# The last stage of a one-core attention and expert kernel: who adds the fourth pick, and who adds the normed sums to x

## The chip, the cores and the metric

The kernel runs on one core of one Trainium2 chip. Its time is the device time of one execution in microseconds (us). The median of three executions of the kernel before is 880.84 us (880.16 to 884.67). The profile comes from a separate profiled execution, which took 880.86 us.

A core has four engines that compute: TensorE (PE in the profile; PEld are its weight loads), VectorE (DVE), ScalarE (ACT) and GpSimd (POOL). SyncE (SP) here only issues transfers. Each engine runs its own list of instructions in order, and the lists meet through semaphores. A name with q behind it (SPq, POOLq) is an engine's sequencer, which handles waits, branches and the issue of transfers.

## The reference

The input x is 16 sequences of 512 tokens with 128 numbers each. There are two layers, each added to x after a layer norm:

```python
x = x + _layernorm(_L0_attn_ref(_layernorm(x), W1, b1, w2, b2, Wc, bc))   # attention
x = x + _layernorm(_L0_ffn_ref(_layernorm(x), keys, w1, b1, w2, b2, rw, rb))   # 16 experts
# in _L0_ffn_ref:
topv, topi = jax.lax.top_k(logits, TOP_K)             # TOP_K = 4 of 16 experts per token
w = jax.nn.softmax(topv, axis=-1)
hidden = gelu(einsum('blef' of x, w1) + b1)
exp_out = einsum(hidden, w2) + b2
sel = jnp.take_along_axis(exp_out, topi[..., None], axis=2)
fused = jnp.sum(w[..., None] * sel, axis=2)           # four rows per token are added
```

The last stage computes the `sum` of four weighted expert rows per token, the second layer's norm of that sum, and its addition to x.

## The kernel before, in words

The tokens are worked in NB = 16 batches of 512. A batch is held as [128 partitions, BT = 4 tokens, 128 numbers], so one batch of `X` or `R` is 128x512 float32, 256 KB. The attention layer comes first, batch by batch. It also routes the tokens, and GpSimd sends the routed rows to a table in device memory. A loop over tiles of 256 rows then computes the experts (TensorE, ScalarE, VectorE), and GpSimd sends the weighted results back to `expert_out` (L581). `R` then already holds the part of the sum that comes from the bias b2.

The last stage is what the change touches. For each batch b:

- SyncE loads the batch's *picks*: four rows per token, 1 MB, from `expert_out` (L539). There are eleven pick buffers (parts of `rows_all`, `outs`, `spare` and of the weight tiles `W1S` and `W2S`). So batches 11 to 15 wait until the buffer's first user has read it: `summed`, and `fourth_v` or `fourth_pool` where another engine also reads it.
- TensorE adds picks by multiplying them with the identity matrix into one of four PSUM buffers (L1116, `psS[b % 4]`), and signals `summed`. It adds four picks in batches 2 and 3 and three picks elsewhere. From batch 4 it first waits for `z_ready` of the batch four earlier, which frees the PSUM buffer.
- The fourth pick is added to `R` by VectorE in batches 0 and 1 (L1535) and by GpSimd in batches 4 to 15 (`add_fourth`, L607).
- VectorE adds the PSUM sum to `R` (L1545, `z_ready`) and takes statistics of the four tokens (L1548).
- Batches are normed in groups: `NORM_GROUPS = ((0, 4), (4, 4), (8, 4), (12, 3), (15, 1))`. Behind a group's last statistics VectorE runs `norm_steps` (L113 to L143): 15 small operations on 128x16, 128x12 or 128x4, most of which wait for the one before. They give scale and shift.
- ScalarE norms `R` in place, token by token, four operations a batch (L867, `zn_ready`).
- GpSimd adds the normed `R` to `X` (`add_x`, L612, `added`).
- SyncE stores `X` to the output, one 256 KB transfer a batch (L542), and waits until all have landed (`stored`). All engines meet at the end of the block (L467).

The order on each engine is the order of the code. Nothing schedules it.

Of the kernel before, what the change touches and what calls it, by code (L numbers as in the profile page):

```python
# [5 lines left out]
ALU = mybir.AluOpType  # L6
# [10 lines left out]
NB, T = 16, 512  # L17
TOKENS = NB * T
BT = T // P
# [3 lines left out]
E, K = 16, 4  # L23
# [41 lines left out]


FOURTH_V = (0, 1)
FOURTH_POOL = tuple(range(4, NB))


class Signal:
# [74 lines left out]
def build(nc, x, W1, b1, w2, b2, Wc, bc, keys, fw1, fb1, fw2, fb2, rw, rb, out):  # L146
# [7 lines left out]
    with ExitStack() as ctx:  # L154
# [6 lines left out]
        def sem(name):  # L161
            return ctx.enter_context(nc.semaphore(name))
# [12 lines left out]
        with ExitStack() as work:  # L175
# [245 lines left out]
            picks_in = [sem(f"picks_in{i}") for i in range(len(picks))]  # L421
            summed = sem("summed")
            fourth_v = sem("fourth_v")
            fourth_pool = sem("fourth_pool")
            z_ready = sem("z_ready")
            z_steps = sem("z_steps")
            ln4_ready = sem("ln4_ready")
            zn_ready = sem("zn_ready")
            added = sem("added")
            stored = sem("stored")  # L430
            expert_tiles = expert_out[:, :].rearrange("(j p k) d -> p j k d", p=P, k=K)
            TSTEPS = 3
# [34 lines left out]
            with nc.Block() as block:  # L467
                @block.sync
                def _(sp):
                    def load_x(q):  # L470
                        at = slice(X_CUTS[q], X_CUTS[q + 1])
                        sp.dma_start(X[:, at, :], x_tiles[:, at, :]).then_inc(x_in[q], 16)

                    load_x(0)
                    load_x(1)
                    for m in range(GROUPS):
                        e = slice(2 * m, 2 * m + 2)
                        sp.dma_start(raw1[:, e].rearrange("p e (c d) -> p e c d", c=FC), w1_src[:, e]).then_inc(raw_in[m], 16)
                        sp.dma_start(raw2[:, e], w2_src[:, e, :]).then_inc(raw_in[m], 16)
                        if m == 3:  # L480
                            load_x(2)
                    load_x(3)
                    load_x(4)

                    def load(n, h, q):
                        sp.wait_ge(turned.sem, turned.free(n, GROUP))
                        sp.wait_ge(match_ready.sem, match_ready.free(n, GROUP))
                        at = sp.value_load(tile_tab[0:1, 1, bass.ds(n, 1)], min_val=0, max_val=E * REGION)
                        sp.dma_start(rows2[q][:], dispatch[bass.ds(at, SLOTS), :].rearrange("(h p) w -> p h w", p=P))\
                          .then_inc(rows_in[q], 16)  # L490

                    def pad(at):
                        sp.dma_start(dispatch[bass.ds(at, SLOTS), :].rearrange("(h p) w -> p h w", p=P), blank[:])\
                          .then_inc(padded, 16)

                    sp.wait_ge(tab_ready, 1)
                    for b in range(FULL_AT[0] + 1):
                        landed(sp, b)
                    at_turn = full_tiles(FULL_AT[0]) // TURN
                    for k in range(TURN):  # L500
                        load(*tile(0, k))
                    sp.wait_ge(pads_at, 1)
                    pad(E * REGION)
                    for e in range(E):
                        load(*tile(1 + e // TURN, e % TURN))
                        pad(sp.value_load(pad_at[0:1, e:e + 1], min_val=e * REGION, max_val=e * REGION + TOKENS))
                    with sp.Fori(1 + E // TURN, at_turn) as t:
                        for k in range(TURN):
                            load(*tile(t, k))
                    for b in FULL_AT[1:]:  # L510
                        landed(sp, b)
                        if b == FULL_AT[-1]:
                            break
                        for k in range(TURN):
                            load(*tile(at_turn, k))
                        at_turn += 1
                        assert at_turn * TURN <= full_tiles(b)
                    sp.wait_ge(padded, 16 * (E + 1))
                    with sp.Fori(at_turn, TILES // TURN) as t:
                        for k in range(TURN):  # L520
                            load(*tile(t, k))


                    sp.wait_ge(groups_set, 1)
                    used = sp.value_load(all_groups[0:1, 0:1], min_val=TOKENS * K // SLOTS // GROUP, max_val=TILES // GROUP)
                    for q in range(GROUP):
                        sp.wait_ge(returned[q], used * 32)
                    for b in range(NB):
                        if b == EARLY:
                            sp.wait_ge(up_psum.sem, up_psum.done(TILES - 1, 1))  # L530
                        elif b == EARLY + 4:
                            sp.wait_ge(down_psum.sem, down_psum.done(TILES - 1))
                        elif b >= len(picks):
                            sp.wait_ge(summed, b - len(picks) + 1)
                            if b - len(picks) in FOURTH_V:
                                sp.wait_ge(fourth_v, FOURTH_V.index(b - len(picks)) + 1)
                            if b - len(picks) in FOURTH_POOL:
                                sp.wait_ge(fourth_pool, FOURTH_POOL.index(b - len(picks)) + 1)
                        sp.dma_start(picks[picks_of(b)], expert_tiles[:, b * BT:(b + 1) * BT]).then_inc(picks_in[picks_of(b)], 16)  # L539
                    for b in range(NB):  # L540
                        sp.wait_ge(added, b + 1)
                        sp.dma_start(out_tiles[:, b * BT:(b + 1) * BT, :], X[:, b * BT:(b + 1) * BT, :]).then_inc(stored, 16)  # L542
                    sp.wait_ge(stored, 16 * NB)

                @block.gpsimd
                def _(pool):
# [54 lines left out]
                        for k in range(TURN):  # L601
                            send(*tile(t, k))

                    def add_fourth(b):
                        picked_up(pool, b)
                        at = slice(b * BT, (b + 1) * BT)
                        pool.tensor_tensor(R[:, at, :], R[:, at, :], picks[picks_of(b)][:, :, K - 1, :], ALU.add).then_inc(fourth_pool, 1)  # L607

                    def add_x(b):
                        pool.wait_ge(zn_ready, b + 1)  # L610
                        at = slice(b * BT, (b + 1) * BT)
                        pool.tensor_tensor(X[:, at, :], X[:, at, :], R[:, at, :], ALU.add).then_inc(added, 1)  # L612

                    pool.wait_ge(b2_ready, NB)
                    for b in range(4, 8):
                        add_fourth(b)
                    for b in range(4):
                        add_x(b)
                        add_fourth(b + 8)
                    for b in range(4, 8):  # L620
                        add_fourth(b + 8)
                        add_x(b)
                    for b in range(8, NB):
                        add_x(b)
                    for q in range(GROUP):
                        pool.wait_ge(returned[q], 32 * (TILES // GROUP))

# [244 lines left out]
                def _(pe):  # L872
# [237 lines left out]
                    for b in range(NB):  # L1110
                        picked_up(pe, b)
                        if b >= 4:
                            pe.wait_ge(z_ready, b - 3)
                        parts = K - 1 if b in FOURTH_V or b in FOURTH_POOL else K
                        for k in range(parts):
                            ins = pe.matmul(psS[b % 4], ident[:], picks[picks_of(b)][:, :, k, :], start=(k == 0), stop=(k == parts - 1))  # L1116
                        ins.then_inc(summed, 1)
# [2 lines left out]
                def _(v):  # L1120
# [405 lines left out]
                    for k in range(TURN):  # L1526
                        if k + 2 < TURN:
                            head(*tile(LAST, k + 2))
                        split_and_choose(*tile(LAST, k))

                    v.wait_ge(b2_ready, NB)
                    for n, b in enumerate(FOURTH_V):
                        at = slice(b * BT, (b + 1) * BT)
                        picked_up(v, b)
                        v.tensor_tensor(R[:, at, :], R[:, at, :], picks[picks_of(b)][:, :, K - 1, :], ALU.add).then_inc(fourth_v, 1)  # L1535
                    c = Chain(z_steps, 0, 0)
                    for g, (b0, count) in enumerate(NORM_GROUPS):
                        for b in range(b0, b0 + count):
                            at = slice(b * BT, (b + 1) * BT)
                            if b in FOURTH_V:  # L1540
                                v.wait_ge(fourth_v, FOURTH_V.index(b) + 1)
                            if b in FOURTH_POOL:
                                v.wait_ge(fourth_pool, FOURTH_POOL.index(b) + 1)
                            v.wait_ge(summed, b + 1)
                            v.tensor_tensor(R[:, at, :], psS[b % 4], R[:, at, :], ALU.add).then_inc(z_ready, 1)  # L1545
                            v.wait_ge(z_ready, b + 1)
                            for t in range(BT):
                                ins = v.bn_stats(zstats[:, (b - b0) * BT + t, :], R[:, b * BT + t, :])  # L1548
                        ins.then_inc(c.sem, c.step())
                        n = count * BT  # L1550
                        if g >= 2:
                            v.wait_ge(zn_ready, sum(NORM_GROUPS[g - 2]))
                        norm_steps(v, c, zstats[:, 0:n], ln4[g % 2][:, 0, 0:n], ln4[g % 2][:, 1, 0:n], zscr[:, :, 0:n], ln4_ready,
                                   nmr2[:, b0 * BT:b0 * BT + n])

# [26 lines left out]
```

## Time and profile before

| | value |
|---|---|
| median of three runs | 880.84 us |
| profiled execution | 880.86 us, of which the span is 879.1 us |
| share of the span busy: PE, DVE, ACT, POOL | 84%, 83%, 69%, 68% |
| last expert matmuls; first matmul of the last stage | about 802 us |
| last operation of TensorE, VectorE, ScalarE, GpSimd | 850.6, 867.0, 868.7, 870.0 us |
| last store issued; branch behind its landing | 870.0; 872.3 us |
| end of the span | 879.1 us |

The span runs from the first instruction to the last. The profiled execution is 1.76 us longer than its span (880.86 less 879.1). Times in rows are counted from the span's start. "Idle before" is how long an engine did nothing before an operation, and the name behind the arrow is what ended it. The granted clock is the share of TensorE's full 2.4 GHz that it was given.

### The profile page before, as it was taken

The page shows a single profiled execution, that of the slowest core. Times are in us where ns is not written, and L with a number is a line of the kernel's source. Part 1 is how long each engine was busy: PE and PEld are TensorE (multiplying, and loading weights), DVE is VectorE, ACT ScalarE, POOL GpSimd, SP SyncE. Part 2 cuts the span into 40 slices and gives each one's busy share as a digit, 9 for nine tenths or more (in the row PEclk, how much of TensorE's full clock was granted, in tenths as well). Part 3 has the DMA queues.
Part 4 walks back from the last instruction along what each step waited for, and adds up shares of the span by engine and source line. Part 5 has one row for each costly group of instructions (what it writes and reads, how often), then busy time and mean ns, then how long its engine had stood idle before and what let it go on. Part 6 is the DMA issues. An engine that isn't in the chain of part 4 may idle for free.

```text
span 879.1 us, 27064 instructions
## 1 busy us (share of the span) xinstructions
PE 739.8 (84%) x6997; PEld 573.1 (65%) x6998; DVE 730.2 (83%) x2515; ACT 602.3 (69%) x1507; POOL 594.7 (68%) x593
## 2 busy tenths in 40 slices
PE   4788888888888644999999999999999999988950
PEld 2555455545554432888888888888888898875420
DVE  5468898888888864989898999998999999985994
ACT  5655565555645431988988898888889898882252
POOL 2005777777777777777777777777777766664762
PEclk9678998899889755999999999999999999999985
DMA  9901111111111113443333323333333322257932
GB/s 274 310 3 41 58 58 58 62 57 58 59 58 62 55 57 101 141 144 123 99 97 95 98 95 96 99 96 95 99 96 96 100 89 77 73 175 264 384 95 72
DMA packets 92379, 93.83 MB, mean 107 GB/s; under 512 B 13074, under 2 KB 72059, under 8 KB 92329
## 3 DMA queue, kind: packets, MB, share of 16 engines
q1 hardware_dynamic: 74080, 57.31, 22.1%
q0 software_dynamic: 17568, 35.77, 11.1%
q8 instruction: 16, 0.26, 0.1%
q10 hardware_dynamic: 680, 0.22, 0.1%
q14 instruction: 35, 0.28, 0.1%
HBM read 50.87 MB, written 44.45 MB: 108 GB/s over the span
## 4 chain that ended last, share of the span: by engine, by line
PE 50%; DVE 22%; issue 11%; ACT 9%; POOL 3%; DMA 3%; ACTq 1%; DVEq 0%; SPq 0%; POOLq 0%
PE bank L943 6%; PE psU L1062 6%; PE psU L1064 5%; PE psU L1063 5%; PE bank L1078 5%; PE bank L1080 5%; PE bank L1082 5%; PE bank L1046 3%; POOL expert_out L581 3%; PE bank L968 2%; DMA expert_out<-xproj,back 2%; DVE outs L1251 2%; ACT outs L725 2%; DVE hT L1492 2%; ACT xT L819 2%
## 5 line engine op out<-in xcount | busy, mean ns | idle before, releaser
L581 POOL DMA_INDIRECT expert_out<-xproj,back x288 | 300.2, 1042 | 103.4 <-issue 79.4
L573 POOL DMA_INDIRECT dispatch<-rows_all,place x256 | 254.2, 993 | 99.3 <-issue 76.8
L1078 PE MATMUL bank<-W2S,hT 128*128 x1152 | 158.6, 219 | 4.9 <-issue 2.1
L1062 PE MATMUL psU<-xT,W1S 128*128 128x256 f16 x576 | 158.5, 275 | 4.1 <-issue 1.2
L1080 PE MATMUL bank<-W2S,hT 128*128 x1152 | 158.8, 219 | 0.0
L1082 PE MATMUL bank<-W2S,wctx 128*128 x1152 | 158.3, 219 | 0.0
L1063 PE MATMUL psU<-xT,W1S 128*128 128x256 f16 x576 | 157.8, 274 | 0.0
L1064 PE MATMUL psU<-xT,W1S 128*128 128x256 f16 x576 | 157.7, 274 | 0.0
L819 ACT ACTIVATE xn<-psU,b1T,unscale 128x256 f32<-128x256 f32 x288 | 139.7, 564 | 25.4 <-DVE wctx L1494 10.4
L819 ACT ACTIVATE xT<-psU,b1T,unscale 128x256 f32<-128x256 f32 x288 | 139.6, 564 | 16.8 <-issue 7.5
L1494 DVE SCALAR_TENSOR_TENSOR wctx<-xn,scales,hT 128x512 f16<-128x512 f32 x144 | 108.3, 752 | 5.1
L1494 DVE SCALAR_TENSOR_TENSOR wctx<-xT,scales,hT 128x512 f16<-128x512 f32 x144 | 108.2, 752 | 5.1
L1078 PEld LDWEIGHTS bank<-W2S,hT 128*128 128x128 f16 x1152 | 88.7, 98 | 17.6 <-issue 11.1
L835 ACT ACTIVATE xproj<-bank,meta 128x128 f32<-128x128 f32 x288 | 91.6, 380 | 5.8 <-PE bank L1082 5.8
L1082 PEld LDWEIGHTS bank<-W2S,wctx 128*128 128x128 f16 x1152 | 88.5, 98 | 0.0
L1080 PEld LDWEIGHTS bank<-W2S,hT 128*128 128x128 f16 x1152 | 85.2, 98 | 0.6
L1492 DVE TENSOR_SCALAR hT<-xn,scales 128x512 f16<-128x512 f32 x144 | 76.9, 534 | 7.2 <-ACT xn L819 3.7
L827 ACT ACTIVATE xT<-bank 128x256 f32<-128x256 f32 x144 | 57.9, 402 | 21.2 <-PE bank L1046 20.1
L1062 PEld LDWEIGHTS psU<-xT,W1S 128*128 x576 | 56.1, 97 | 25.0 <-issue 11.4
L1492 DVE TENSOR_SCALAR hT<-xT,scales 128x512 f16<-128x512 f32 x144 | 69.7, 484 | 2.8 <-PE bank L1082 2.6
L1046 PE MATMUL bank<-ident,rows 128*128 128x128 f16 x576 | 56.4, 221 | 17.9 <-issue 10.6
L1064 PEld LDWEIGHTS psU<-xT,W1S 128*128 x576 | 56.6, 98 | 7.5
(283 smaller groups left out, 1344.2 us busy)
## 6 DMA issues: line engine op xcount, KB each, us to landing
rows<-dispatch SPq DMA_DIRECT2D x144, 144.0 KB
W1S<-expert_out SPq DMA_DIRECT2D x6, 1024.0 KB, 13.0
expert_out<-xproj,back POOLq DMA_INDIRECT x288
W1S<-in_L_ffn_w_dram SPq DMA_DIRECT2D x8, 512.0 KB, 7.6
W2S<-in_L_ffn_w_dram SPq DMA_DIRECT2D x8, 512.0 KB, 8.7
dispatch<-rows_all,place POOLq DMA_INDIRECT x256, 2.3
W2S<-expert_out SPq DMA_DIRECT2D x4, 1024.0 KB, 14.6
out_dram<-X SPq DMA_DIRECT2D x16, 256.0 KB, 2.3
```

What stands on the lines that cost most here:

```text
L573: pool.indirect_dma_start(dispatch[:, :], bass.IndirectOffsetOnAxis(ap=place[u][:, j * K + k:j * K + k + 1], axis=0), rows[u][:, j, :], No ...
L581: pool.indirect_dma_start(expert_out[:, :], bass.IndirectOffsetOnAxis(ap=back[q][:, s:s + 1], axis=0), y[q][:, s, :], None, bounds_check=l ...
L819: ins = act.activation(act_h[u][:, cc, :], psU[u][:, cc, :], ACT.Gelu, bias=b1T[:, bass.ds(e * FC + cc, 1)], scale=unscale[:, 0:1])
L835: ins = act.activation(y[q][:, s, :], psY[s][:, 0:D], ACT.Copy, scale=meta[q][:, 2 * s + 1:2 * s + 2])
L1062: pe.matmul(psU[u][:, cc, :], wh, hi, start=True, stop=False)
L1063: pe.matmul(psU[u][:, cc, :], wh, lo, start=False, stop=False)
L1064: ins = pe.matmul(psU[u][:, cc, :], wl, hi, start=False, stop=True)
L1078: pe.matmul(psY[s][:, 0:D], h_hi[u][:, cc, rows_of[s]], wh, start=(cc == 0), stop=False)
L1080: pe.matmul(psY[s][:, 0:D], h_hi[u][:, cc, rows_of[s]], wl, start=False, stop=False)
L1082: ins = pe.matmul(psY[s][:, 0:D], h_lo[u][:, cc, rows_of[s]], wh, start=False, stop=(cc == FC - 1))
L1492: v.tensor_scalar(h_hi[u][:, s, :], act_h[u][:, s, :], scales[:, 2:3], None, ALU.mult).then_inc(c.sem, c.step())
L1494: v.scalar_tensor_tensor(h_lo[u][:, s, :], act_h[u][:, s, :], scales[:, 2:3], h_hi[u][:, s, :], ALU.mult, ALU.subtract).then_inc(h_ready.s ...
```

## The change

GpSimd's list ends with its last send. TensorE adds all four picks in batches 2 to 15, and three in batches 0 and 1. VectorE still adds the fourth pick of batches 0 and 1, now each just ahead of its batch's PSUM sum. VectorE also adds normed sums to `X`: behind the statistics of batch b, from group 2 on, it adds batch b - 8, and behind the last `norm_steps` it adds batches 8 to 15. SyncE waits for `added_late` instead of `added`, and for `summed` alone before the load of batch 15.

```diff
-FOURTH_POOL = tuple(range(4, NB))
+LATE_X = tuple(range(NB))
...
                     for b in range(NB):
-                        sp.wait_ge(added, b + 1)
+                        if b in LATE_X:
+                            sp.wait_ge(added_late, LATE_X.index(b) + 1)
+                        else:
+                            sp.wait_ge(added, b + 1)
                         sp.dma_start(out_tiles[:, b * BT:(b + 1) * BT, :], X[:, b * BT:(b + 1) * BT, :]).then_inc(stored, 16)
...
-                    pool.wait_ge(b2_ready, NB)
-                    for b in range(4, 8):
-                        add_fourth(b)
-                    for b in range(4):
-                        add_x(b)
-                        add_fourth(b + 8)
-                    for b in range(4, 8):
-                        add_fourth(b + 8)
-                        add_x(b)
-                    for b in range(8, NB):
-                        add_x(b)
...
-                        parts = K - 1 if b in FOURTH_V or b in FOURTH_POOL else K
+                        parts = K - 1 if b in FOURTH_V else K
...
+                    def add_x(b):
+                        if b in LATE_X:
+                            at = slice(b * BT, (b + 1) * BT)
+                            v.wait_ge(zn_ready, b + 1)
+                            v.tensor_tensor(X[:, at, :], X[:, at, :], R[:, at, :], ALU.add).then_inc(added_late, 1)
+
                     v.wait_ge(b2_ready, NB)
-                    for n, b in enumerate(FOURTH_V):
-                        at = slice(b * BT, (b + 1) * BT)
-                        picked_up(v, b)
-                        v.tensor_tensor(R[:, at, :], R[:, at, :], picks[picks_of(b)][:, :, K - 1, :], ALU.add).then_inc(fourth_v, 1)
...
                             if b in FOURTH_V:
+                                picked_up(v, b)
+                                v.tensor_tensor(R[:, at, :], R[:, at, :], picks[picks_of(b)][:, :, K - 1, :], ALU.add).then_inc(fourth_v, 1)
                                 v.wait_ge(fourth_v, FOURTH_V.index(b) + 1)
...
                             for t in range(BT):
                                 ins = v.bn_stats(zstats[:, (b - b0) * BT + t, :], R[:, b * BT + t, :])
-                        ins.then_inc(c.sem, c.step())
+                            if b == b0 + count - 1:
+                                ins.then_inc(c.sem, c.step())
+                            if g >= 2:
+                                add_x(b - 8)
...
+                    for b in range(8, NB):
+                        add_x(b)
```

First place, GpSimd from the end of its sending loop on. Before (L607 adds a fourth pick, L612 adds to `X`; the last row is the end of the block):

```order
L600 COMPARE_AND_BRANCH
L607 ISA
L607 TENSOR_TENSOR R<-R,W1S 128x512 [waits picks_in4,b2_ready]
L607 TENSOR_TENSOR R<-R,W1S 128x512 [waits picks_in5]
L607 TENSOR_TENSOR R<-R,W1S 128x512 [waits picks_in6]
L607 TENSOR_TENSOR R<-R,W2S 128x512 [waits picks_in7]
L612 TENSOR_TENSOR X<-X,R 128x512 [waits zn_ready]
L607 TENSOR_TENSOR R<-R,W2S 128x512 [waits picks_in8]
```

And now, GpSimd's last rows:

```order
L582 DMA expert_out<-xproj,back 32768x128 [waits y_ready]
L582 DMA expert_out<-xproj,back 32768x128
L601 REGISTER_ALU
L601 COMPARE_AND_BRANCH
L467 UNCONDITIONAL_BRANCH [waits returned2,returned3,returned1,returned0]
```

All 28 additions are gone from it, and so is the ISA row that stands between the sends and the additions.

Second place, VectorE in the third group (batches 8 and 9). Before:

```order
L1545 TENSOR_TENSOR R<-bank,R 128x512 [waits summed,fourth_pool]
L1548 BN_STATS zstats<-R 128x6 [waits z_ready]
L1548 BN_STATS zstats<-R 128x6 x3
L1545 TENSOR_TENSOR R<-bank,R 128x512 [waits summed,fourth_pool]
L1548 BN_STATS zstats<-R 128x6 [waits z_ready]
L1548 BN_STATS zstats<-R 128x6 x3
```

And now (L1515 adds batch 0, then batch 1, to `X`):

```order
L1527 TENSOR_TENSOR R<-bank,R 128x512 [waits summed]
L1530 BN_STATS zstats<-R 128x6 [waits z_ready]
L1530 BN_STATS zstats<-R 128x6 x3
L1515 TENSOR_TENSOR X<-X,R 128x512 [waits zn_ready]
L1527 TENSOR_TENSOR R<-bank,R 128x512 [waits summed]
L1530 BN_STATS zstats<-R 128x6 [waits z_ready]
L1530 BN_STATS zstats<-R 128x6 x3
L1515 TENSOR_TENSOR X<-X,R 128x512 [waits zn_ready]
```

One addition to `X` stands behind each batch's statistics, and the wait for GpSimd is gone.

Third place, the end of VectorE's list. Before:

```order
L132 SCALAR_TENSOR_TENSOR zscr<-zscr 128x4 [waits z_steps]
L134 SCALAR_TENSOR_TENSOR zscr<-zscr 128x4 [waits z_steps]
L136 SCALAR_TENSOR_TENSOR ln_0<-zscr 128x4 [waits z_steps]
L141 SCALAR_TENSOR_TENSOR ln_0<-zscr,ln_0 128x4 [waits z_steps]
L143 SCALAR_TENSOR_TENSOR ln_0<-ln_0,nmr 128x4 [waits z_steps]
L467 UNCONDITIONAL_BRANCH
```

And now:

```order
L134 SCALAR_TENSOR_TENSOR zscr<-zscr 128x4 [waits z_steps]
L136 SCALAR_TENSOR_TENSOR ln_0<-zscr 128x4 [waits z_steps]
L141 SCALAR_TENSOR_TENSOR ln_0<-zscr,ln_0 128x4 [waits z_steps]
L143 SCALAR_TENSOR_TENSOR ln_0<-ln_0,nmr 128x4 [waits z_steps]
L1515 TENSOR_TENSOR X<-X,R 128x512 [waits zn_ready] x8
L467 UNCONDITIONAL_BRANCH
```

Eight additions, batches 8 to 15, stand in a row behind the last scale and shift.

## Rows read from the trace of the kernel before

**Rows 1.** Instructions of the block's end, L467: engine, operation, ns, start

```profile
L467 POOLq EVENT_SEMAPHORE  x2: 17/17/17, 878.9 to 879.0; - x2
...
L467 POOLq DRAIN  x1: 9817/9817/9817, 869.0 to 869.0; - x1
L467 SPq COMPARE_BRANCH  x1: 38/38/38, 872.3 to 872.3; - x1
L467 SPq DRAIN  x1: 7/7/7, 872.5 to 872.5; - x1
```

**Rows 2.** SyncE's waits from 860 us on: us, times, longest

```profile
SPq L467 <- PEq L467: 6.5, 1, 6.5
```

**Rows 3.** Chain that ended last, last stage: start, us, what

```profile
814.29 0.70 DVE R L1545
...
859.72 4.73 ACT R L867 x12
...
868.75 1.26 POOL X L612
```

**Rows 4.** Timeline, VectorE's small steps beside GpSimd: start, us, engine, line

```profile
816.26 3.70 POOL L607 TENSOR_TENSOR R<-R,W1S 128x512 f32<-128x512 f32 x3 [9.35 <-issue]
816.34 1.21 DVE L117 SCALAR_TENSOR_TENSOR zscr<-zscr 128x16 f32<-128x16 f32 x1
```

**Rows 5.** Timeline of VectorE's last three groups

```profile
848.10 0.17 DVE L119 SCALAR_TENSOR_TENSOR zscr<-zscr 128x16 f32<-128x16 f32 x1
...
850.18 0.17 DVE L143 SCALAR_TENSOR_TENSOR ln<-ln,nmr 128x16 f32<-128x16 f32 x1
850.27 0.68 DVE L1545 TENSOR_TENSOR R<-bank,R 128x512 f32<-128x512 f32 x1
...
850.99 0.88 DVE L1548 BATCH_NORM_STATS2 zstats<-R 128x6 f32<-128x128 f32 x4
851.78 0.68 DVE L1545 TENSOR_TENSOR R<-bank,R 128x512 f32<-128x512 f32 x1
...
854.96 0.18 DVE L113 SCALAR_TENSOR_TENSOR zscr<-zstats 128x12 f32<-128x12 f32 x1
...
855.36 1.12 DVE L117 SCALAR_TENSOR_TENSOR zscr<-zscr 128x12 f32<-128x12 f32 x1
```

**Rows 6.** Timeline of TensorE's picks, batches 1 to 5

```profile
804.65 2.74 PE L1116 MATMUL bank<-outs,ident 128*128 128x512 f32 x6
...
807.23 3.60 PE L1116 MATMUL psU<-spare,ident 128*128 128x512 f32 x8
...
810.66 3.60 PE L1116 MATMUL psU<-W1S,ident 128*128 128x512 f32 x8
...
814.09 5.31 PE L1116 MATMUL bank<-W1S,ident 128*128 128x512 f32 x12
```

**Rows 7.** Busy by stretch: PE, PEld, DVE, ACT, POOL, then clock, DMA share, GB/s

```profile
825.00:830.00 5.00, 5.00 (x13) 2.13 (x13) 4.87 (x16) 4.20 (x11) 5.00 (x5) 1.00 1.05 386
...
840.00:845.00 5.00, 5.00 (x10) 2.08 (x9) 4.83 (x16) 3.94 (x11) 5.00 (x5) 0.70 0.37 105
```

**Rows 8.** Timeline, TensorE's one wait in the stage

```profile
838.39 4.23 PE L1116 MATMUL bank<-outs,ident 128*128 128x512 f32 x6 [3.53 <-DVE R L1545]
```

**Rows 9.** Timeline, VectorE's additions of two SBUF tiles

```profile
800.22 0.69 DVE L1535 TENSOR_TENSOR R<-R,rows_all 128x512 f32<-128x512 f32 x1
...
800.83 0.68 DVE L1535 TENSOR_TENSOR R<-R,outs 128x512 f32<-128x512 f32 x1
```

**Rows 10.** Busy by half microsecond, the last store alone

```profile
870.50:871.00 0.50, 0.00 (x0) 0.00 (x0) 0.00 (x0) 0.00 (x0) 0.00 (x0) 0.50 0.05 14
871.00:871.50 0.50, 0.00 (x0) 0.00 (x0) 0.00 (x0) 0.00 (x0) 0.00 (x0) 0.50 0.96 292
871.50:872.00 0.50, 0.00 (x0) 0.00 (x0) 0.00 (x0) 0.00 (x0) 0.00 (x0) 0.50 0.74 218
```

**Rows 11.** DMA issues of the page: KB each, us from issue to landing

```profile
out_dram<-X SPq DMA_DIRECT2D x16, 256.0 KB, 2.3
```

More of the change, by code:

```diff
@@ L423, in build @@
             fourth_v = sem("fourth_v")
-            fourth_pool = sem("fourth_pool")
             z_ready = sem("z_ready")
@@ L429, in build @@
             added = sem("added")
+            added_late = sem("added_late")
             stored = sem("stored")
@@ L536, in _ @@
                                 sp.wait_ge(fourth_v, FOURTH_V.index(b - len(picks)) + 1)
-                            if b - len(picks) in FOURTH_POOL:
-                                sp.wait_ge(fourth_pool, FOURTH_POOL.index(b - len(picks)) + 1)
                         sp.dma_start(picks[picks_of(b)], expert_tiles[:, b * BT:(b + 1) * BT]).then_inc(picks_in[picks_of(b)], 16)
                     for b in range(NB):
-                        sp.wait_ge(added, b + 1)
+                        if b in LATE_X:
+                            sp.wait_ge(added_late, LATE_X.index(b) + 1)
+                        else:
+                            sp.wait_ge(added, b + 1)
                         sp.dma_start(out_tiles[:, b * BT:(b + 1) * BT, :], X[:, b * BT:(b + 1) * BT, :]).then_inc(stored, 16)
@@ L602, in _ @@
                             send(*tile(t, k))
-                    def add_fourth(b):
-                        picked_up(pool, b)
-                        at = slice(b * BT, (b + 1) * BT)
[L607 to L612, printed above, removed]
-                    pool.wait_ge(b2_ready, NB)
-                    for b in range(4, 8):
-                        add_fourth(b)
-                    for b in range(4):
-                        add_x(b)
-                        add_fourth(b + 8)
-                    for b in range(4, 8):
-                        add_fourth(b + 8)
-                        add_x(b)
-                    for b in range(8, NB):
-                        add_x(b)
                     for q in range(GROUP):
@@ L1529, in _ @@
                         split_and_choose(*tile(LAST, k))
+                    def add_x(b):
[3 more added lines that the diff above has]
+                            v.tensor_tensor(X[:, at, :], X[:, at, :], R[:, at, :], ALU.add).then_inc(added_late, 1)
                     v.wait_ge(b2_ready, NB)
-                    for n, b in enumerate(FOURTH_V):
-                        at = slice(b * BT, (b + 1) * BT)
-                        picked_up(v, b)
-                        v.tensor_tensor(R[:, at, :], R[:, at, :], picks[picks_of(b)][:, :, K - 1, :], ALU.add).then_inc(fourth_v, 1)
                     c = Chain(z_steps, 0, 0)
@@ L1540, in _ @@
                             if b in FOURTH_V:
+                                picked_up(v, b)
+                                v.tensor_tensor(R[:, at, :], R[:, at, :], picks[picks_of(b)][:, :, K - 1, :], ALU.add).then_inc(fourth_v, 1)
                                 v.wait_ge(fourth_v, FOURTH_V.index(b) + 1)
-                            if b in FOURTH_POOL:
-                                v.wait_ge(fourth_pool, FOURTH_POOL.index(b) + 1)
                             v.wait_ge(summed, b + 1)
```

## The prediction

> **What bounds the kernel now.** I read the chain that ended last first. In the last stage it runs through TensorE's picks up to 814.3 us, from there through VectorE without a gap until ScalarE's norm at 859.7, and at the end through GpSimd's last addition to x at 868.75 [rows 3]. So from 814 us on VectorE is the bound, not TensorE. TensorE even waits for it once, 3.53 us [rows 8].
>
> The timeline says why VectorE is late. One of its small norm steps on 128x16 takes 0.17 us when GpSimd is silent [rows 5], but 1.21 us right beside GpSimd's addition, which started 0.08 us earlier and takes 1.23 us (3.70 for three) [rows 4]. The long ones end where a GpSimd addition ends. A group's norm steps, undisturbed, would take from L113 to L117 0.40 us, (854.96 to 855.36), then 11 more steps at 0.208 us each (848.10 to 850.18 is ten steps), 2.69 us up to the last step's start, and 0.09 until the next operation, 2.78 in all [rows 5]. Each long step adds 1.0 us to that.
>
> The Trainium skill's page SBUF — State Buffer (section SBUF: two separate sides) says that VectorE and GpSimd share one port pair as an exclusive lock, held for a whole instruction, against a VectorE operation with two SBUF inputs. The trace agrees: 1.21 against 0.17 us. By it the moved additions cannot be blocked once GpSimd adds nothing.
>
> Next I read the end of the block, because the span ends at 879.1 us but the last store's landing is seen at 872.3, where SyncE's branch runs [rows 1]. SyncE then waits 6.5 us [rows 2]. The row names TensorE's queue, which had long been done. The late one is GpSimd: its drain starts at 869.0 and takes 9.8 us, so it ends at 878.85, and GpSimd's semaphore instructions at 878.9 release everybody [rows 1]. Its last addition had ended at 868.75 + 1.26 = 870.01 [rows 3], so the drain outlasts it by 8.8 us, and SyncE's drain at 872.5 by 6.4 us. The same engine was also silent for 9.35 us before its first addition [rows 4]. I take both as a price of GpSimd changing between sends and tile arithmetic. What matters is only that the second one lies behind the last store.
>
> **The change part by part.**
>
> *GpSimd.* 28 additions go. Its list now ends with the last send near 807 us, so its drain starts there. How long a drain takes behind sends alone isn't shown. The bounds are 0 and the 9.8 us seen [rows 1]. Either ends before 820 us, 50 us ahead of the end, so I take it as hidden. That removes the 6.4 us between SyncE's drain and the end.
>
> *TensorE.* Four picks instead of three in batches 4 to 15. A batch of three takes 2.58 us (804.65 to 807.23), one of four 3.43 (807.23 to 810.66, 810.66 to 814.09) [rows 6]. That is 12 x 0.85 = 10.2 us more on TensorE. It was hidden behind VectorE before and now sets the pace: batch 4 starts at 814.09 as before, batch 14 is summed at 814.09 + 11 x 3.43 = 851.8, and batch 15 at 855.3. VectorE sees a sum 0.20 us after the next batch's first matmul (814.09, 814.29) [rows 3, 6]: 852.0 and 855.5. Bounds of a pick batch: 3.43 us at the full clock, twice that at 1.2 GHz. I take 3.43, since the clock stood at 1.00 with TensorE busy all through 825 to 830 [rows 7] and the continuous stretch only goes on. The loads don't hold it: 386 GB/s [rows 7] is 1 MB in 2.7 us, faster than 3.43.
>
> *VectorE keeps up.* A batch's sum and statistics take 0.72 + 0.79 = 1.51 us (850.27, 850.99, 851.78) [rows 5]. An addition of two SBUF tiles takes 0.69 us, and the next may start 0.61 later (800.22, 800.83) [rows 9]. From group 2 on that is 1.51 + 0.61 + 2.78/4 = 2.8 us a batch against TensorE's 3.43. So the first eight additions to x (4.9 us) lie in VectorE's idle time. If TensorE weren't slower, they would be on the path. The additions wait for ScalarE's norm of two groups earlier, long done. Queued behind such a wait would be the next PSUM sum and through it TensorE's bank, but there are four banks. Fourth picks of batches 0 and 1: the one of batch 1 moves behind batch 0's statistics, where VectorE waits for TensorE's sum of batch 1 anyway (a batch of three takes TensorE 2.58 us and VectorE 1.51 + 0.61). It costs nothing.
>
> *The tail, step by step.* Batch 14's sum starts at 852.0. Statistics and addition: 852.0 + 1.51 = 853.5, and + 0.61 = 854.1 for L113. + 2.69 = 856.8 for the last step, 856.9 for batch 15's sum (ready since 855.5, so VectorE is late here by 1.4 us). + 1.51 + 0.61 = 859.0 for the last group's L113, + 2.69 = 861.7, and 861.8 for the addition of batch 8. ScalarE meanwhile norms group 3 from 857.0 to 861.7 (4.73 us for 12 [rows 3]) and batch 15 until 863.5. The eighth addition starts 7 x 0.61 later, at 866.1, and ends at 866.8. Before it was 870.0. ScalarE is ahead of every one of them.
>
> *The stores.* This is where the gain shrinks. Before, additions to x came at least 1.26 us apart, the time of one on GpSimd [rows 3]. Now eight come 0.61 us apart. One store of 256 KB takes (0.05 + 0.96 + 0.74) x 0.5 = 0.875 us of all 16 DMA engines [rows 10], starting 1.0 us after the addition's end and landing 0.4 us after the data (2.3 us from issue [rows 11]). A burst of eight isn't shown. Lower bound: the additions set the pace, 866.8 + 2.3 = 869.1. Upper bound: the stores queue one behind another, 862.5 + 1.0 + 8 x 0.875 + 0.4 = 870.9. I take the upper one, as the rows show the engines 96% busy with one store. The landing moves from 872.3 to 870.9, a gain of 1.4 us.
>
> The Trainium skill's page DMA: Bandwidth & Descriptors (section Specifications) says that pieces of 512 B suffice for line rate. By it the stores, whose pieces are 512 B, would run at the picks' 386 GB/s and not at 292 [rows 7, 10]. The row disagrees, and the rule is the second case below.
>
> *Sum.* Landing 870.9, SyncE's drain 0.2 later (872.3, 872.5), the release 0.2 more (878.85 to 879.1) [rows 1]: the span ends at 871.3 instead of 879.1, 7.8 us less (6.4 of the drain, 1.4 of the landing). Against the profiled execution's own 880.86 that is **873.1 us**. The median of the runs shown is 880.84, so the same number holds for it.
>
> **The rivals.**
>
> *Second case: stores in a burst overlap better.* At 386 GB/s a store takes 0.68 us: 862.5 + 1.0 + 8 x 0.68 + 0.4 = 869.3, so 871.5 us. For it: while picks were loaded the engines moved 386 GB/s. Against it: 292 at a share of 0.96.
>
> *The drain stays at the end.* If GpSimd's drain (or what it waits for) belongs to the program's end and not to its additions, the 6.4 us stay and only the stores' 1.4 us are gained: 879.5 us, no change. For it: nothing in the trace shows a drain of GpSimd behind sends alone, and the row names no cause. Against it: VectorE's, ScalarE's and TensorE's drains end with their own last work, and GpSimd's starts with its own last work, before the last landing.
>
> *The other side: TensorE becomes the bound at half clock.* Before, TensorE's clock fell to 0.70 in 840 to 845 [rows 7], behind its one wait. If it falls in the new stage, a batch takes 6.87 us. Five batches (11 to 15) at that rate put the last sum 17.2 us later, 1.4 of which VectorE's own lateness hides: 873.1 + 15.8 = 888.9 us. It decides from four batches on: they give 885.4, just over 0.5% slower. For it: ten microseconds more work on TensorE. Against it: the fall came behind a wait that the forecast removes, since VectorE is done with batch b - 4 well before TensorE needs its bank.
>
> **How the numbers follow.** Forecast 873.1: 0.76. Second case 871.5: 0.14. Drain at the end 879.5: 0.06. Half clock 888.9: 0.04. A change within 0.5% (4.4 us) is what a measurement of this kernel can't tell from none. The first two are faster (0.90), the third is the same (0.06), the fourth slower (0.04). The range starts below the second case and the lower bound of the stores, at 870.5, and ends at 876.5, which leaves room for half a batch's worth of TensorE delay (1.7 us) and for the spread of single runs above their median. The two cases outside hold 0.10.
>
> **What would show it.** Right: TensorE without a wait from 802 to 855 at clock 1.00; small steps of VectorE all near 0.17 us; VectorE's last addition ending near 866.8; GpSimd's drain starting near 807; SyncE's branch at the end near 870.9 and the span's end 0.4 us behind it; eight stores with a time to landing that grows to 4 us. Wrong: a drain of GpSimd that ends after the last landing; a norm step still over 1 us; TensorE waiting for VectorE or for picks; a granted clock below 1.00 before 855 us; VectorE's additions at 1.2 us instead of 0.6.

## The result, and the profile after

The changed kernel takes 877.75 us in the median of 15 runs (873.72 to 879.72), the kernel before 881.58 us beside it (15 runs). The ratio is 0.9947, with a 95% interval of 0.9928 to 0.9965. So the change gains about 0.5%, and the prediction of 873.1 us, with a range of 870.5 to 876.5, was too low. Of the 4.6 us between it and the median, 0.7 are in the kernel before, which the prediction had at 880.84 us. In ratios, 0.9912 was forecast and 0.9947 came. The profiled execution took 879.72 us, its span is 877.9 us.

The last stage did what the sum said. From its first matmul to the end of the span it took 879.1 - 802.0 = 77.1 us before and takes 877.9 - 808.5 = 69.4 us now. The sum had 69.3. But the stage starts 6.5 us later in this execution, which was also the longest of the 15. These are the timeline rows of the changed kernel, last stage (start us, us, engine, line, operation, idle before):

```profile
808.51 2.79 PE L1096 MATMUL bank<-rows_all,ident 128*128 128x512 f32 x6
...
820.59 7.03 PE L1096 MATMUL bank<-W1S,ident 128*128 128x512 f32 x16
...
854.92 7.03 PE L1096 MATMUL psU<-W1S,ident 128*128 128x512 f32 x16
...
858.55 0.69 DVE L1527 TENSOR_TENSOR R<-psU,R 128x512 f32<-128x512 f32 x1 [1.10 <-PE psU L1096]
...
861.05 0.17 DVE L117 SCALAR_TENSOR_TENSOR zscr<-zscr 128x12 f32<-128x12 f32 x1
...
863.39 0.68 DVE L1527 TENSOR_TENSOR R<-psU,R 128x512 f32<-128x512 f32 x1
...
868.09 4.89 DVE L1515 TENSOR_TENSOR X<-X,R 128x512 f32<-128x512 f32 x8
```

Read against [rows 3 to 6]: batches 14 and 15 are one group of 16 matmuls, 3.43 us a batch, without a pause. L117 takes 0.17 us where it took 1.12. VectorE now waits 1.10 us for TensorE ahead of batch 14's sum, which before was ready early. The eight additions to x stand in one piece of 4.89 us at the end, as the order said.

The end of GpSimd's list and of the block. First its last send in the timeline, then instructions of L467 (ns, start), which answer to [rows 1]:

```profile
812.43 0.98 POOL L582 DMA_INDIRECT expert_out<-xproj,back  x1 [0.31 <-issue]
```

```profile
L467 POOLq EVENT_SEMAPHORE  x2: 17/17/17, 877.8 to 877.8; - x2
...
L467 POOLq DRAIN  x1: 8809/8809/8809, 818.4 to 818.4; - x1
...
L467 SPq COMPARE_BRANCH  x1: 38/38/38, 877.5 to 877.5; - x1
L467 SPq DRAIN  x1: 7/7/7, 877.7 to 877.7; - x1
```

GpSimd's drain takes 8.8 us from its own start and ends at 827.2, long before the last store, and the span ends 0.2 us behind SyncE's drain. The drain starts 5.0 us behind the end of the last send (813.41), because GpSimd first waits until the last sends have landed (`returned`). The stores, in stretches of 1 us (busy time of PE, PEld, DVE, ACT, POOL, then clock, DMA share, GB/s), answer to [rows 10]:

```profile
869.00:870.00 1.00, 0.00 (x0) 0.00 (x0) 1.00 (x3) 0.85 (x3) 0.00 (x0) 0.50 0.27 78
870.00:871.00 1.00, 0.00 (x0) 0.00 (x0) 1.00 (x2) 0.00 (x0) 0.00 (x0) 0.50 1.01 278
...
873.00:874.00 1.00, 0.00 (x0) 0.00 (x0) 0.00 (x0) 0.00 (x0) 0.00 (x0) 0.50 1.00 288
...
876.00:877.00 1.00, 0.00 (x0) 0.00 (x0) 0.00 (x0) 0.00 (x0) 0.00 (x0) 0.50 0.95 284
877.00:878.00 1.00, 0.00 (x0) 0.00 (x0) 0.00 (x0) 0.00 (x0) 0.00 (x0) 0.50 0.07 19
```

Eight stores keep all DMA engines busy for 7.3 us at 278 to 289 GB/s, long after the last addition has ended at 872.98. They don't overlap better than one after the other.

The 6.5 us stand at the very beginning. First GpSimd and TensorE of the kernel before, in rows that the prediction had not read:

```profile
0.92 0.20 POOL L548 MEMSET upto<- 128x128 f32 x1
1.41 0.15 POOL L549 IOTA iota_i<- 128x16 int32 x1 [0.29 <-issue]
...
10.69 0.45 PE L875 MATMUL bank<-ident,spare 128*128 128x128 f32 x1 [10.69 <-DMA bc<-in_L_attn_bc_dram]
...
18.73 0.28 PE L884 MATMUL bank<-ident,keys_n 16*128 16x16 f32 x1
```

And the same instructions of the changed kernel, whose code up to there is the same:

```profile
0.92 0.20 POOL L549 MEMSET upto<- 128x128 f32 x1
...
13.49 0.14 POOL L550 IOTA iota_i<- 128x16 int32 x1 [12.38 <-issue]
...
14.34 0.29 POOL L557 TENSOR_SCALAR_AFFINE_SELECT upto<-upto 128x128 f32<-128x128 f32 x1
...
14.69 0.47 PE L855 MATMUL bank<-ident,spare 128*128 128x128 f32 x1 [14.69 <-POOL upto L557]
...
24.18 0.26 PE L864 MATMUL bank<-ident,keys_n 16*128 16x16 f32 x1 [1.35 <-DMA spare<-in_L_ffn_b_dram]
```

GpSimd is silent for 12.38 us ahead of its first iota, where it was silent for 0.29. In both kernels an instruction that configures GpSimd (MODIFY_POOL_CONFIG) stands in that gap, at 1.1 us after and at 1.3 us before, so the instructions to run are the same and only the time behind them differs. TensorE's first matmul waits for the identity matrix that GpSimd makes behind the iota, and starts 4.0 us later. A second matmul waits for small loads that GpSimd issues behind that, and starts 5.4 us later (18.73, 24.18).

### The profile page after: what moved, and what is told of

The parts are those of the page before. It is cut to its first block, busy times and chain, and to the rows that moved or that the text cites. A ratio compares the mean times of both kernels' runs of the same rounds, so it can differ in the third digit from the quotient of the medians.

```text
span 877.9 us, 27084 instructions
## 1 busy us (share of the span) xinstructions
PE 750.4 (85%) x7021; PEld 578.7 (66%) x7022; DVE 722.2 (82%) x2531; ACT 601.5 (69%) x1507; POOL 559.3 (64%) x565
## 4 chain that ended last, share of the span: by engine, by line
PE 61%; DVE 17%; issue 9%; ACT 8%; POOL 2%; DMA 2%; DVEq 0%; ACTq 0%; SPq 0%; POOLq 0%
PE psU L1042 7%; PE bank L923 7%; PE psU L1044 6%; PE psU L1043 6%; PE bank L1058 6%; PE bank L1060 6%; PE bank L1062 6%; PE bank L1026 3%; PE bank L1096 3%; PE psU L1096 3%; PE bank L948 2%; DVE outs L1231 2%; ACT outs L705 2%; ACT xn L642 2%; ACT xT L799 2%
```

## The experiments

The theory after the result, A: GpSimd needs its code for iota and tile arithmetic in place. The kernel before ended with tile arithmetic on GpSimd, so the next execution found that code. The changed kernel's last GpSimd instruction that needs code of its own is the `partition_all_reduce` near the start, so each execution has to fetch the other code first. The trace supports this reading: configuring instructions stand ahead of the first iota (1.1 us) and of the `partition_all_reduce` (18.6 us), in the kernel before also ahead of the first addition (807.0 us), and ahead of none of the sends. The rival, B: the late start comes from the build or from DMA traffic at the start.

In what follows the stage runs from its first matmul to the end of the span, in the profiled execution. "First iota" and "first matmul" are starts in us.

**Early touch.** The changed kernel and one tiny addition on GpSimd behind its last send:

```diff
+                    pool.memset(touch_s[:], 0.0).then_inc(touched, 1)
+                    pool.wait_ge(touched, 1)
+                    pool.tensor_tensor(touch_s[:], touch_s[:], touch_s[:], ALU.add).then_inc(touched, 1)
                     for q in range(GROUP):
                         pool.wait_ge(returned[q], 32 * (TILES // GROUP))
```

> The changed kernel plus one tiny addition on GpSimd (128x4, on a scratch tile) right behind its last send; nothing reads its result. Theory A (GpSimd's code for iota and tile arithmetic must be in place when an execution starts, and only an execution that ended with tile arithmetic leaves it there): the silence of 12.4 us between GpSimd's memset and its first iota falls to about 0.3 us, the last stage starts near 802 us instead of 808.5, the stage keeps its 69.5 us, and the time is 873.2 us (872 to 875). Theory B (the later start comes from the build, from the placement of code or from DMA traffic at the start): the silence stays or moves by chance, and the time stays near 877.8 us.

Measured: 873.98 us, ratio to before 0.9906 (0.9871 to 0.9940). GpSimd's first iota and its last addition in the timeline (of the second profile of this kernel, below; in the first the iota is at 1.41 too):

```profile
1.41 0.15 POOL L552 IOTA iota_i<- 128x16 int32 x1 [0.29 <-issue]
...
819.78 0.19 POOL L609 TENSOR_TENSOR touch_s<-touch_s 128x4 f32<-128x4 f32 x1 [9.47 <-issue]
```

The silence of 12 us at the start is gone and stands as 9.5 us behind the sends, where nothing waits for GpSimd. The stage starts at 802.8 and takes 69.4 us. A is borne out, B is not.

**Only the picks.** TensorE adds all four picks from batch 2 on, GpSimd still adds to x:

```diff
-FOURTH_POOL = tuple(range(4, NB))
+FOURTH_POOL = ()
```

(and `add_x(b)` for all 16 batches in order is all that is left of GpSimd's additions)

> Only the first half of the change: TensorE adds all four picks from batch 2 on, GpSimd still adds the normed sums to x (16 additions, the last one behind ScalarE's last norm). GpSimd ends with tile arithmetic, so by theory A the start is as in the kernel before (last stage from 802 us). TensorE sets the pace to batch 14 (852 us), VectorE has no additions to x but a few norm steps blocked by GpSimd in the last two groups, GpSimd's last addition ends near 865.7, and its drain of 8.8 us ends the kernel: span 874.6, time 876.4 us (875 to 878). If the drain were not tied to GpSimd's last work the end would be the last store's landing, 868 us, and the time 870.5.

Measured: 879.47 us (ratio 0.9974, 0.9952 to 0.9995); first iota at 1.41, stage 74.2 us. Its end, instructions of L467:

```profile
L467 POOLq DRAIN  x1: 9817/9817/9817, 865.4 to 865.4; - x1
...
L467 SPq DRAIN  x1: 7/7/7, 868.9 to 868.9; - x1
```

The start and the tail are as expected: the last addition ends at 866.4, the drain at 875.2, 6.3 us behind SyncE's. The stage is 1.6 us longer than I had it (74.2 against 72.6). GpSimd's additions still block norm steps in the last group, where three take 1.08 to 1.16 us. The median lies about 3 us above the expected time; the stage accounts for 1.6 of them, and the kernel before ran 1.6 us higher beside it, too (882.49 against 880.84). So the first half of the change alone is worth a quarter of a per cent. The drain keeps its place.

**Only the additions to x.** The kernel before with `add_x` on VectorE as in the changed kernel; GpSimd keeps `add_fourth(b)` for batches 4 to 15.

> Only the second half: VectorE adds the normed sums to x as in the changed kernel, GpSimd still adds the fourth pick of batches 4 to 15 and nothing else. GpSimd ends with tile arithmetic near 835 us and its drain is hidden: by theory A the start is that of the kernel before and the tail that of the changed one. VectorE's first two groups of norm steps stay blocked (6.9 us and about 7.6 us), the rest runs undisturbed; its last norm step is near 861.5, as in the sum of the prediction. Time 873 us (872 to 875). Theory B gives no reason for either side at the start. If the blocked norm steps were what the change gained from, this would be 5 us or more slower than the early-touch kernel.

Measured: 874.21 us (0.9889, 0.9851 to 0.9927); first iota at 1.41, stage 70.4 us. As expected. Timeline of VectorE's first group of norm steps:

```profile
818.05 0.17 DVE L122 TENSOR_SCALAR zscr<-zscr 128x16 int32<-128x16 int32 x1
818.26 1.23 DVE L125 SCALAR_TENSOR_TENSOR zscr<-zscr 128x16 f32<-128x16 f32 x1
```

Eight steps of that group take 1.2 us each and two of the second group 1.1, and yet the stage is only 1.0 us longer than the full change's. So moving the additions to x alone gives 6.7 of the 7.7 us by which the stage became shorter. That move does two things, which this run doesn't separate: it takes GpSimd's drain out of the tail, and it unblocks the norm steps of the last three groups, where eight of the 17 long steps of the kernel before stood. The late touch prices the drain by itself.

**Late touch.** The early-touch kernel and one more tiny addition on GpSimd at the very end:

```diff
+                    pool.wait_ge(added_late, NB)
+                    pool.wait_ge(touched, 2)
+                    pool.tensor_tensor(touch_s[:], touch_s[:], touch_s[:], ALU.add).then_inc(touched, 1)
```

> The early-touch kernel plus one more tiny addition on GpSimd that waits for VectorE's last addition to x. It prices the drain alone: the start is as in the kernel before, the stage as in the changed one, and GpSimd's last work ends near 867.0 us in place of 810. If a drain of 8.8 us follows GpSimd's last work wherever that lies, the span ends at 867.0 + 8.8 + 0.2 = 876.1 and the time is 877.9 us, 4.7 more than the early-touch kernel. If the drain belongs to something else (the amount of arithmetic, or the start of the next execution), the time equals that of the early-touch kernel.

Measured: 878.90 us (0.9943, 0.9920 to 0.9966), 4.9 us above the early touch; stage 74.0 us against 69.4. The drain's price is the sum's (4.6 against 4.7 us):

```profile
863.33 0.20 POOL L614 TENSOR_TENSOR touch_s<-touch_s 128x4 f32<-128x4 f32 x1 [48.88 <-DVE X L1523]
```

```profile
L469 POOLq DRAIN  x1: 9057/9057/9057, 863.3 to 863.3; - x1
L469 SPq COMPARE_BRANCH  x1: 38/38/38, 867.6 to 867.6; - x1
```

(Timeline of the late touch, then instructions of the block's end.) An addition of 512 numbers, 0.20 us long, puts the end 8.8 us behind itself: 863.53 + 8.8 = 872.4.

**All-reduce behind the touch.** To turn A around: the early touch, then once more the kind of instruction that leaves other code in place.

```diff
+                    pool.wait_ge(touched, 3)
+                    pool.partition_all_reduce(touch_s[:], touch_in[:], P, bass.bass_isa.ReduceOp.max).then_inc(touched, 1)
```

> The early-touch kernel with one more GpSimd instruction behind the tiny addition: a partition_all_reduce on a scratch tile of zeros, the same kind of instruction that is GpSimd's last one needing its own code in the changed kernel. Both lie near 810 to 840 us, where nothing waits for GpSimd. Theory A (what counts is which code GpSimd's last configuration left for the next execution): the start is slow again, with about 12 us of silence ahead of the first iota, and the time is that of the changed kernel, 877 to 878 us, while the last stage keeps 69.4 us. Theory C (any additional GpSimd work behind the sends, or simply another build, cures the start): the silence stays at 0.3 us and the time near 874.

Measured: 874.07 us in the median of five (0.9910, 0.9877 to 0.9944). The timeline shows the silence again:

```profile
12.67 0.14 POOL L553 IOTA iota_i<- 128x16 int32 x1 [11.55 <-issue]
...
13.86 0.47 PE L864 MATMUL bank<-ident,spare 128*128 128x128 f32 x1 [13.86 <-POOL upto L560]
...
819.50 0.19 POOL L611 TENSOR_TENSOR touch_s<-touch_s 128x4 f32<-128x4 f32 x1 [9.40 <-issue]
825.89 0.39 POOL L613 PARTITION_ALL_REDUCE touch_s<-touch_in  x1 [6.20 <-issue]
```

So theory C falls, and the silence goes by which code was fetched last. But the time was level with the early touch, against A.

**Additions spread.** Two attempts at something better. The early touch, with fewer additions left for the end:

```diff
+ADD_BEHIND = {8: (0,), 9: (1,), 10: (2,), 11: (3,), 12: (4,), 13: (5, 6), 14: (7,), 15: (8, 9, 10, 11)}
...
-                            if g >= 2:
-                                add_x(b - 8)
+                            for late in ADD_BEHIND.get(b, ()):
+                                add_x(late)
...
-                    for b in range(8, NB):
+                    for b in range(12, NB):
                         add_x(b)
```

> The early-touch kernel with the additions to x spread differently: batch 12 is followed by the addition of 4, batch 13 by 5 and 6, batch 14 by 7, batch 15 by 8, 9, 10 and 11, and only 12 to 15 stand behind the last norm steps. VectorE does one addition less on the path (7 moves into its idle time ahead of batch 14), so its last addition ends 0.6 us earlier. The stores of 8 to 11 leave before the last norm steps, and four instead of eight are left in the burst: with 0.9 us each the last landing is near 870.6 + 1.0 + 4 x 0.9 + 0.4 = 875.6 on the changed kernel's time axis instead of 877.5. Theory S (the burst of stores ends the kernel): 2 us less than the early-touch kernel, stage 67.4 us, time 872. Theory V (VectorE's last addition ends it): 0.6 us less.

Measured: 871.20 us (0.9876, 0.9846 to 0.9906), stage 67.5 us, 1.9 less, as theory S had it. In stretches of 1 us:

```profile
862.00:863.00 1.00, 0.00 (x0) 0.00 (x0) 1.00 (x3) 1.00 (x4) 0.00 (x0) 0.50 0.03 9
863.00:864.00 1.00, 0.00 (x0) 0.00 (x0) 1.00 (x2) 0.47 (x2) 0.00 (x0) 0.50 0.64 181
864.00:865.00 1.00, 0.00 (x0) 0.00 (x0) 0.19 (x1) 0.00 (x0) 0.00 (x0) 0.50 1.01 293
...
866.00:867.00 1.00, 0.00 (x0) 0.00 (x0) 0.00 (x0) 0.00 (x0) 0.00 (x0) 0.50 0.94 280
```

The DMA engines pause at 862, when the first four stores are done, and the last burst is 3.6 us long instead of 7.3. The same spread on the kernel with GpSimd's fourth picks:

> The kernel in which GpSimd adds the fourth picks and VectorE adds to x, with the same spread of the additions as in the other spread kernel. Its VectorE is the bound throughout, so moving the addition of 7 forward gains nothing there; the four stores less in the burst gain 1.3 to 1.9 us on its stage of 70.4 us: stage 68.5 to 69.1 us, time 873 us, and about 1 us behind the other spread kernel.

Measured: 874.90 us (0.9897, 0.9868 to 0.9925), stage 69.5 us, 0.9 less than without the spread. The least expected value was 1.3.

**Early touch again**, beside these three on the same chip:

> The early-touch kernel once more, on the same chip as the two spread kernels and the one with the all-reduce, to compare them without a chip between them. Stage 69.4 us, first iota at 1.4 us, time 874 us. Theory A puts it 3.5 to 4.5 us ahead of the kernel with the all-reduce behind the touch; theory B and theory C put it level with it.

Measured: 874.00 us (0.9889, 0.9860 to 0.9918), first iota 1.41, stage 69.4 us. Its stage started at 805.3, though, 2.5 us later than in its first profile. Theory A had put it 3.5 to 4.5 us ahead of the kernel with the all-reduce (874.07); it wasn't.

**The four side by side.** With one chip and more executions of each:

> The changed kernel again, beside the three others on one chip. So far the silence ahead of the first iota (12.4 us here, 11.6 us with the all-reduce, 0.3 us in all kernels that end GpSimd's arithmetic with a tile addition) moved TensorE's first matmul from a mean of 10.4 us (eight profiles) to 14.7 and 13.9. Theory A1 (this delay runs through to the end): first matmul near 14.3 us, stage 69.4 us, time 3.9 us above the early-touch kernel of this call, 877.8 us. Theory A2 (the delay is swallowed by slack or by the scatter between executions before the last stage): level with the early-touch kernel within 1 us.

> The kernel with the tiny addition and the all-reduce behind it, again. Its profile showed the silence (first iota at 12.7 us), yet its five times had a median of 874.1, level with the early-touch kernel's 874.0. Theory A1: that was the scatter of five executions, and the median comes to 877 to 878 us, as the changed kernel. Theory A2: it stays within 1 us of the early-touch kernel, at 874.

> The early-touch kernel for the third time, as the yardstick of this call: first iota at 1.4 us, first matmul near 10.4 us, stage 69.4 us, time 874 us.

> The early-touch kernel with spread additions again: stage 67.5 us as in its first profile, time 872 us, 1.9 us ahead of the early-touch kernel of this call.

| kernel | median us | ratio to before (95%) | first iota | first matmul | stage starts | stage us |
|---|---|---|---|---|---|---|
| changed | 876.91 | 0.9936 (0.9917 to 0.9954) | 13.2 | 14.4 | 807.0 | 69.4 |
| touch, all-reduce | 877.33 | 0.9936 (0.9912 to 0.9959) | 12.1 | 13.3 | 807.6 | 69.5 |
| early touch | 873.74 | 0.9911 (0.9894 to 0.9927) | 1.4 | 11.0 | 802.3 | 69.4 |
| early touch, spread | 875.24 | 0.9914 (0.9888 to 0.9940) | 1.4 | 9.1 | 802.1 | 67.6 |

This bears A1 out: the medians of the two kernels whose first iota is late are 3.2 and 3.6 us above the early touch. All executions together: the changed kernel has a mean of 877.1 us (21 runs), the touch with the all-reduce 876.1 (11), the early touch 874.2 (17). So the delay costs 1.9 to 2.9 us by all executions, less than these medians say. That the first five of the all-reduce were scatter is the likely reading, not a shown one.

This scatter is visible in the profiles. The ten with the early iota (the kernel before among them) start the last stage between 798.6 and 805.3 us, 802.2 in the mean. The four with the late one start it between 805.1 and 808.5, 807.0 in the mean: 4.9 us later. The stage itself repeats within 0.1 us for one kernel. It follows that a difference of 2 us, as between the early touch and its spread version, shows in the stage (69.4 against 67.5 and 67.6) and hardly in the median: 871.20 and 875.24 are the same kernel. Over all runs the spread version has a mean of 872.9 us (12 runs) and is the fastest tried, 1.2 us below the early touch. That difference isn't settled by the times.

## Why the prediction was wrong, point by point

- **The bound and the blocked steps: right.** The norm steps all take 0.16 to 0.19 us now. What the steps cost that stay blocked when only `add_x` moves, ten of 17, is at most 1.0 us of stage. What the others had cost is not shown apart from the drain.
- **GpSimd's drain: right, and measured.** It ends 8.8 us behind GpSimd's last work where that is tile work, be it a 128x512 addition, a 128x4 one or the all-reduce. Where sends come last it takes 8809 ns from its own start. That start was forecast near 807, 5 us into the stage, and was at 818.4, 9.9 us into it, behind the wait for the last sends to land. This cost nothing, 50 us ahead of the end. Left in the tail it costs 4.6 us of stage (late touch) or 6.3 us between the two drains (picks only).
- **What I said of its cause: wrong.** I took the drain and the 9.35 us silence [rows 4] as the price of a change between sends and arithmetic. The silence comes with a change of code, but sends needn't be part of it: 6.20 us stood between a tile addition and the all-reduce right behind it. The drain isn't tied to a change, since it is as long behind sends alone.
- **TensorE's pace, VectorE's keeping up, the tail's steps: right.** Counted from the stage's start, batch 15's sum was to start at 54.9 us and the last addition to end at 64.8. It was 863.39 - 808.51 = 54.9 and 872.98 - 808.51 = 64.5.
- **The stores: right at the upper bound.** 0.9 us each in a burst at 288 GB/s. The second case, in which they would run at the 386 GB/s of the loads, did not come, so the stores ran at three quarters of the loads' rate. By the Trainium skill's page DMA: Bandwidth & Descriptors (Specifications), pieces of 512 B, as these stores have, suffice for line rate; the 288 GB/s at a DMA share of 1.00 disagree.
- **The step that failed: "batch 4 starts at 814.09 as before".** I let everything ahead of the last stage stand, as its code did not change, and started the sum at 802.0. The stage started at 808.5 in the profiled execution, and batch 4 at 820.59. By the profiles' means 4.9 of the 6.5 us come from GpSimd's late start, whose best supported cause is code that an execution no longer finds in place, and the rest is scatter. By the times of all executions it is 1.9 to 2.9 us. I had cited the silence ahead of GpSimd's first addition, and the drain, but not asked where GpSimd's next arithmetic stood once the additions were gone: at the top of the next execution. The row was there: an iota only 0.29 us behind its memset, with an instruction for GpSimd's configuration between them, while the same pair cost 9.35 us at 807.
- **The rivals.** None of them was this. The price of the late start, 1.9 to 4.9 us by the way it is taken, eats a quarter to over half of the forecast gain of 7.8, and the median of 877.75 lies between the first case and the one with the drain at the end. That the time fell near the drain's rival is chance, as the drain did leave the tail. With the early touch, which takes only that price away, the time is 874.0, 873.98 and 873.74 us, 0.6 to 0.9 above the forecast and inside its range.
- **The range** had room for what was in the sum, and nothing for the part of the kernel ahead of it, whose end varies by 6.7 us between the ten profiles with the early iota, although their code up to there does the same.

## What to carry to other kernels

When the last use of an engine is removed, look at the first: GpSimd seems to keep the code that the previous execution left, so the end of a kernel can decide how the next execution begins. If GpSimd needs arithmetic at the start, let its list end in a tiny arithmetic instruction, early enough that nothing waits for it (here a tile of 128x4 gave back 3.2 us in the medians of one comparison and 2.9 us in the means of all executions). Let GpSimd be done at least 9 us ahead of the end, since its drain ends that long behind its last instruction. And when additions are bunched, count their stores.

## What the runs showed of the hardware

- Behind an instruction that configures GpSimd, the silence was 8.7 to 10.7 us ahead of tile arithmetic beside the loads of picks, 6.20 and 6.42 us ahead of the all-reduce in the same stretch, and 11.0 to 12.4 us ahead of the iota beside the loads of the weights. None of this is an instruction of its own in the timeline. It reads as "issue". Reading it as the fetch of code is an inference. The Trainium skill's page GPSIMD Engine Reference (section 2.1, Instruction dispatch) says that the first call into freshly loaded code pays about 6 us which no instruction of the profile shows; the all-reduce's 6.20 us agree, and the others are longer here.
- That the code stays from one execution to the next is concluded from 14 profiles: ten kernels whose GpSimd ended in tile arithmetic had the iota at 1.41 us, four whose GpSimd didn't had it at 12.1 to 13.5. The fetch itself was not seen, and what shares the DMA engines with it was not tried.
- A drain of GpSimd ended 8.8 us behind the last tile operation in twelve profiles, and 8.8 us behind its own start in the two whose list ends with sends and the wait for them. What it does in that time stays open.
- TensorE kept a granted clock of 1.00 (2.4 GHz) through the picks of the last stage, in every stretch of 10 us from 802 to 862. In the kernel before, one stretch of 5 us stood at 0.70 [rows 7] behind one wait.
